# First aggregation pass of a four-layer graph network moved into the build of its count matrix, one tile per turn

**Profiler page.** One profiled execution on the slowest core, in us unless ns is written; L12 is line 12 of the kernel. 1 busy time (PEld: TensorE's weight loads), 2 busy tenths in 40 slices (PEclk: granted clock), 3 DMA queues, 4 the chain that ended last, 5 costly groups with the idle time before them and its releaser, 6 DMA issues.

```text
span 8117.2 us, 148281 instructions
## 1 busy us (share of the span) xinstructions
PE 6157.8 (76%) x35779; PEld 4459.2 (55%) x35780; DVE 4622.0 (57%) x12390; ACT 2221.0 (27%) x5372; POOL 1863.2 (23%) x2226
## 2 busy tenths in 40 slices
PE   5466666799986899979999776666666746777776
PEld 4111111487876797858878565555454634444444
DVE  8899999512122212151111659898998565666666
ACT  0266666400000101020000134444442212333333
POOL 0100000000000000000000146656661006777750
PEclk9555555798988898979999989999998877777778
DMA  2244444354978693525555178888883004444431
GB/s 58 72 134 132 132 133 132 137 202 155 337 286 331 279 367 139 202 73 195 202 185 202 64 243 262 263 259 264 260 261 99 0 10 114 127 127 125 127 93 57
DMA packets 675537, 1387.77 MB, mean 171 GB/s; under 512 B 149277, under 2 KB 523085, under 8 KB 623818
## 3 DMA queue, kind: packets, MB, share of 16 engines
q1 hardware_dynamic: 565232, 1053.06, 36.9%
q0 software_dynamic: 107904, 330.32, 13.5%
q10 hardware_dynamic: 2178, 2.08, 0.1%
HBM read 1183.73 MB, written 202.18 MB: 171 GB/s over the span
## 4 chain that ended last, share of the span: by engine, by line
PE 41%; DVE 20%; issue 15%; DMA 10%; DVEq 5%; POOL 5%; ACT 2%; SPq 1%; ACTq 0%; POOLq 0%
PE bank L1049 24%; PE bank L1150 4%; DMA ACC<-joins_d 4%; PE bank L2011 4%; POOL X L1328 2%; DMA X<-kv_table,arena 2%; DVE arena L875 2%; DVE arena L902 2%; DVE ACC L2158 2%; POOL arena L1328 1%; PE bank L1131 1%; DMA arena<-kv_table,arena 1%; DVE arena L648 1%; ACT arena L871 1%; PE bank L1977 1%
## 5 line engine op out<-in xcount | busy, mean ns | idle before, releaser
L1049 PE MATMUL bank<-arena 128*128 128x384 bf16 (+2 forms) x9800 | 1340.7, 297 | 144.4 <-DVE arena L1021 114.4
L1096 DVE TENSOR_REDUCE node_max<-bank 128x128 f32<-128x384 f32 (+2 forms) x392 | 169.6, 433 | 2090.6 <-PE bank L1054 2090.6
L1049 PEld LDWEIGHTS bank<-arena 128*128 128x128 f16 x9800 | 1168.1, 145 | 301.6 <-DVE arena L1021 115.9
L1049 PE MATMUL bank<-arena,ACC 128*128 128x384 bf16 (+2 forms) x9800 | 1054.6, 269 | 99.0 <-DMA ACC<-joins_d 48.5
L856 PE MATMUL bank<-arena 128*128 128x392 f16 x1568 | 776.1, 504 | 387.6 <-DVE arena L875 240.0
L1049 PEld LDWEIGHTS bank<-arena,ACC 128*128 128x128 f16 x9800 | 957.0, 149 | 188.9 <-issue 54.0
L1174 ACT ACTIVATE arena<-bank 128x256 f32<-128x256 f32 (+3 forms) x600 | 202.9, 338 | 2644.5 <-PE bank L1131 2433.9
L1950 POOL DMA_INDIRECT arena<-xp_table,arena x832 | 839.5, 1009 | 264.2 <-issue 254.8
L871 ACT CAST arena<-bank 128x392 f16<-128x392 f32 x1568 | 751.2, 487 | 456.6 <-DVE arena L902 214.4
L1167 POOL COPY arena<-ACC 128x256 f32 (+3 forms) x250 | 80.6, 324 | 3358.6 <-DVE ACC L1100 2766.0
L2011 PE MATMUL bank<-arena 128*128 128x258 f32 x1664 | 665.7, 534 | 224.8 <-DVE ACC L2158 181.3
(11 more groups left out here) (423 smaller groups left out, 9238.5 us busy)
## 6 DMA issues: line engine op xcount, KB each, us to landing
arena<-counts_d SPq DMA_DIRECT2D x200, 1568.0 KB, 6.1
ACC<-counts_d SPq DMA_DIRECT2D x200, 1568.0 KB, 7.0
counts_d<-arena SPq DMA_DIRECT2D x1568, 98.0 KB, 1.7
arena<-seqb_d SPq DMA_DIRECT2D x105, 512.0 KB, 6.1
dlast<-q_table SPq DMA_DIRECT2D x278, 128.0 KB
X<-q_table SPq DMA_DIRECT2D x278, 128.0 KB
norm_work<-q_table SPq DMA_DIRECT2D x138, 128.0 KB
ACC<-q_table SPq DMA_DIRECT2D x138, 128.0 KB
```

The costliest lines, as they stand in the source:

```text
L1049: m = pe.matmul(got[:, 0:3 * w], weights[:, s, :], hsplit[:, s * 3 * w:(s + 1) * 3 * w], start=(s == 0), stop=(extra_rows and s == TILES - 1))
```

**Timings so far.**

- time before, median of 3: 8110.27 us (8105.77 to 8110.56)
- profiled execution, its own time: 8118.92 us
- its span: 8117.2 us
- TensorE busy: 76%
- VectorE busy: 57%
- ScalarE busy: 27%
- GpSimd busy: 23%
- granted TensorE clock, mean: 0.826 of full

**Task.**

```python
# N = 6250 nodes, E = 100000 edges, D = 256
def _gcn_layer(h, W, b, src, dst, norm, n_nodes):
    h = h @ W
    msg = h[src] * norm[:, None]
    out = jax.ops.segment_sum(msg, dst, num_segments=n_nodes)
    return out + b

# layer 0: six such layers, widths 256 -> 128, 64, 32, 64, 128, 256, with relu and a residual norm
# layer 1: one more of width 256; layer 2: attention over the edges; layer 3: graph attention and a gate
```

**Patch.** Dense 0 and the split go ahead of the build; the split features lie in X, which is loaded anew from the input during pass 5. From turn 50 on, SyncE, at visit 9 of a turn, loads one finished tile of counts (it first waits for the stores of the turn before), and in the next turn TensorE puts three of the tile's 49 matmuls behind each visit's product (four behind the last). VectorE sums the three parts of the tile one turn later, in two operations. Tiles 0 to 46 go this way. Tiles 47 and 48, the extra rows (read from SBUF) and a new step, which multiplies all 49 join matrices with the extra rows' result and adds the product to the accumulator, come after the last turn. The tables `lo_tab`, `hi_tab`, `extras` and `joins` get other places, and a table in setup (`dlast`) that had been made there is no longer made.

```diff
@@ tensor engine, the build
+        def tile0_matmul(pe, slot, s):
+            weights = A0[slot][:, 0:EXT * GPT // 2].bitcast(F16).rearrange("p (r s) -> p s r", s=TILES)
+            m = pe.matmul(bank[6 + slot][:, 0:W0], weights[:, s, :], hsplit0[:, s * W0:(s + 1) * W0], start=(s == 0),
+                          stop=(s == TILES - 1), skip_group_check=True)
+            if s == TILES - 1:
+                m.then_inc(agg_ready, 1)
...
+                    if tile is not None:
+                        if j == 0:
+                            pe.wait_ge(b_in[tile % 2], i * 16 + 16 * (tile // 2 + 1))
+                            if tile > 0:
+                                pe.wait_ge(acc_added, i * 2 + tile)
+                        for s in range(3 * j, 3 * j + 3 if j < U - 1 else TILES):
+                            tile0_matmul(pe, tile % 2, s)
...
+            with pe.Fori(0, FIRST // 2) as i:
                 for b in range(2):
+                    turn_(i, b, b, None)
+            turn_(0, FIRST, 0, None)
+            turn_(0, FIRST + 1, 1, 0)
+            with pe.Fori(0, (GTURNS - FIRST - 2) // 2) as i:
+                for b in range(2):
+                    turn_(i, FIRST + 2 + b, b, 1 + b)
+            for tile in range(GTURNS - FIRST - 1, TILES):
+                whole_tile(tile)
...
+            for g in range(-(-TILES // 4)):
+                if g >= 4:
+                    pe.wait_ge(join_added, g - 3)
+                for t in range(4 * g, min(4 * g + 4, TILES)):
+                    for s in range(3):
+                        part = hsplit0[:, (3 * TILES + s) * 128:(3 * TILES + s + 1) * 128]
+                        m = pe.matmul(bank[g % 4][:, (t % 4) * 128:(t % 4 + 1) * 128], joins_back[:, t, :], part, start=(s == 0),
+                                      stop=(s == 2))
+                m.then_inc(joined, 1)
@@ vector engine, in each turn from FIRST + 2 on
+                    if tile is not None and j == 4:
+                        m = summed(i, step, tile)
+                    if tile is not None and j == 6:
+                        st.reached(m)
+                        added(i, step, tile)
@@ sync engine, in each turn from FIRST on
                 for j in range(U):
+                    sp.wait_ge(current_set, i * (step * U) + (n * U + NSLOT + j + 1))
                     sp.dma_start(counts_d[ds(slot[j], P, GPT), :],
                                  current[:, j * EXT:(j + 1) * EXT]).then_inc(slot_out[j], 16)
+                    if tile is not None and j == 9:
+                        for k in range(U):
+                            sp.wait_ge(slot_out[k], i * (step * 16) + (n * 16 + 16))
+                        sp.sem_inc(tiles_asked, 1)
+                        if tile >= 2:
+                            sp.wait_ge(agg_ready, i * step + tile)
+                        sp.sem_inc(tiles_asked, 1)
+                        tile_in(i, step, tile)
@@ order of the stages, here of the scalar engine
-            build_scalar(act)
             dense_scalar(act, 0, D, ACT.Copy)
             split_scalar(act, 0, d_post, TP + 2)
+            build_scalar(act)
@@ ahead of dense 5
+            act.wait_ge(x_tail_set, 2)
+            act.dma_start(X[:, 0:(N // P) * D].rearrange("p (t d) -> p t d", d=D),
+                          a["x"][0:(N // P) * P, :].rearrange("(t p) d -> p t d", p=P)).then_inc(x_in, 16)
```

More of the change, by code:

```diff
@@ L300, in build_program @@
         d_ext = ACC[:, 4992:4992 + GT]
-        lo_tab = ACC[:, 6656:6656 + GT // 2].bitcast(F16)
-        hi_tab = ACC[:, 8320:8320 + GT]
+        lo_tab = dlast[:, 0:GT // 2].bitcast(F16)
+        hi_tab = arena[:, 13200:13200 + GT]
         lo_bits = ACC[:, 9984:9984 + GT]
-        extras = ACC[:, 9984:9984 + EXT * GPT // 2].bitcast(F16)
-        joins = ACC[:, 0:TILES * P // 2].bitcast(F16).rearrange("p (t n) -> p t n", t=TILES)
+        extras = X[:, 9600:9600 + EXT * GPT // 2].bitcast(F16)
+        joins = ACC[:, 6656:6656 + TILES * P // 2].bitcast(F16).rearrange("p (t n) -> p t n", t=TILES)
+        joins_back = arena[:, 0:TILES * P // 2].bitcast(F16).rearrange("p (t n) -> p t n", t=TILES)
         gsm = moments[:, :, :].rearrange("p t s -> p (t s)")
@@ L322, in build_program @@
         hsplit = arena[:, 0:9600].bitcast(BF16)
+        hsplit0 = X[:, 0:9600].bitcast(BF16)
+        A0 = [ACC[:, 6400:9600], ACC[:, 9600:12800]]
+        rest0 = [ACC[:, 9800 + k * 896:9800 + (k + 1) * 896] for k in range(2)]
         A3 = [arena[:, 9600:12800], ACC[:, 6400:9600], ACC[:, 9600:12800]]
@@ L365, in build_program @@
         pair_built = sem("pair_built")
+        joined = sem("joined")
+        join_added = sem("join_added")
+        tiles_asked = sem("tiles_asked")
         product_done = sem("product_done")
@@ L594, in setup_tensor @@
                     pe.transpose(bank[b][:, 0:P], edge_f[:, k, s * P:(s + 1) * P], ident[:, 0:P]).then_inc(setup_pe, 1)
[L596 to L600, removed]
         def setup_scalar(act):
@@ L693, in setup_vector @@
             v.wait_ge(setup_dve, 6 + 2 * VB)
-            v.wait_ge(setup_pe, 6 + 2 * VB)
             st.link(v.tensor_scalar(small[:, 25:26], small[:, 17:18], float(P - 1), None, ALU.is_equal))
[L696 to L702, removed]
         def gsetup_pool(pool):
@@ L835, in gsetup_vector @@
             v.wait_ge(bits_turned, 2)
-            v.memset(ACC[:, 9984 + 2401:9984 + 3136], 0.0).then_inc(bits_ready, 1)
             for b in range(4):
@@ L839, in gsetup_vector @@
                 st.link(v.tensor_copy(hi_tab[:, b * 512:b * 512 + n], bank[4 + b][:, 0:n]))
+            v.sem_inc(bits_ready, 1)
             v.wait_ge(lo_set, 4)
-        def build_tensor(pe):
+        FIRST = 50
+        W0 = 3 * 128
+        FILLED0 = [16 * (TILES - TILES // 2), 16 * (TILES // 2)]
+        def tile0_matmul(pe, slot, s):
[4 more added lines that the diff above has]
+                m.then_inc(agg_ready, 1)
@@ new lines, in build_tensor, with turn_, whole_tile @@
+        def build_tensor(pe):
+            def turn_(i, n, b, tile):
+                for j in range(U):
+                    at = n * U + j
+                    pe.wait_ge(pair_built, i * (2 * U) + (at + 1))
+                    if j % HALF == 0:
+                        pe.wait_ge(lo_built, i * 4 + (at // HALF + 1))
+                    pe.wait_ge(counts_staged, i * (2 * U) + (at + 1))
+                    if j == 0:
+                        pe.wait_ge(ext_kept, i * 2 + (n + 1))
+                    pe.matmul(bank[j % 4][:, 0:EXT], lo_now[:, j, :], hi_now[:, j, 0:EXT], start=True, stop=True)
+                    m = pe.matmul(bank[4 + b][:, 0:TILES], lo_now[:, j, :], hi_now[:, j, EXT:HW_], start=(j == 0),
+                                  stop=(j == U - 1), skip_group_check=True)
+                    m.then_inc(product_done, 1)
+                    if tile is not None:
+                        if j == 0:
+                            pe.wait_ge(b_in[tile % 2], i * 16 + 16 * (tile // 2 + 1))
[3 more added lines that the diff above has]
+                            tile0_matmul(pe, tile % 2, s)
+            def whole_tile(tile):
+                pe.wait_ge(b_in[tile % 2], 16 * (tile // 2 + 1))
+                pe.wait_ge(acc_added, tile)
+                for s in range(TILES):
+                    tile0_matmul(pe, tile % 2, s)
@@ L843, in build_tensor @@
             pe.sem_inc(agg_ready, 1)
-            pe.wait_ge(lo_set, 4)
             pe.wait_ge(pair_built, 1)
-            with pe.Fori(0, GTURNS // 2) as i:
+            pe.wait_ge(split_low, SPLITS)
+            with pe.Fori(0, FIRST // 2) as i:
                 for b in range(2):
[L848 to L859, removed]
+                    turn_(i, b, b, None)
@@ new lines, in build_tensor @@
+            turn_(0, FIRST, 0, None)
[5 more added lines that the diff above has]
+                whole_tile(tile)
+            pe.wait_ge(ext_kept, 2 + GTURNS)
+            pe.wait_ge(acc_added, TILES)
+            weights = extras.rearrange("p (r s) -> p s r", s=TILES)
+            for s in range(TILES):
+                m = pe.matmul(bank[6 + TILES % 2][:, 0:W0], weights[:, s, :], hsplit0[:, s * W0:(s + 1) * W0], start=(s == 0),
+                              stop=(s == TILES - 1))
@@ new lines, in build_tensor @@
+            m.then_inc(agg_ready, 1)
+            pe.wait_ge(acc_added, SEQ + 1)
+            pe.wait_ge(joins_out, 32)
+            pe.wait_ge(counts_staged, GV + 4)
+            for g in range(-(-TILES // 4)):
[7 more added lines that the diff above has]
+                m.then_inc(joined, 1)
@@ L863, in build_scalar @@
             act.sem_inc(ext_kept, 2)
-            act.wait_ge(bits_ready, 3)
+            act.wait_ge(bits_ready, 4)
             with act.Fori(0, GTURNS // 2) as i:
@@ L881, in build_low, with build_vector, turn_, summed @@
                             ALU.is_equal).then_inc(lo_built, 1)
-        def build_vector(v, regs):
+        def build_vector(v, st, regs):
+            def turn_(i, step, n, tile):
```

(129 more changed lines are left out.)

**Effect.** New time over old: 1.0036, so close to no change.

| | before | after |
|---|---|---|
| time, median of 14 | 8113.82 us (8105.77 to 8135.01) | 8143.34 us (8128.09 to 8164.69) |
| ratio, 95% interval | | 1.0036 [1.0027, 1.0045] |
| span of the profiled execution | 8117.2 us | 8136.4 us |
| first matmul of dense 1 (pass 0 is over) | 1977.4 us | 1978.8 us |
| a turn of the build, without and with a tile | 12.14 us | 12.14 and 19.96 us |

Slower by 0.36%, where 2.8% less was forecast. 19.96 us is the mean pitch of the tile loads in the merged turns (46 intervals from 1005.89 to 1923.87 us).

A forecast was written before the change was run, and what follows sets the result against it. VectorE paces the build, TensorE pass 0; a new circle sets the merged turns. Of 416 us removed, 55 left behind, 10 for dense 0 and 120 for the circle come off: 231 us gained, about 7880 us, range 7790 to 8000.

The forecast's parts named there:

- the size of that circle: Merged turns of the build: landing, visits, copy and add, next load take 14.7 us, 2.6 over the old turn, 120 us.
- From landing to the end of visit 9's add: In a merged turn: some ten TensorE visits of 0.67 us, about 6.7 us, then copy and add, 1.5 us.
- The load: In the merged turn's circle: the tile asked for at visit 9 lands 6.1 us later or more, put at 6.5 us.
- The clock: Merged turns: with TensorE three quarters busy, nearly full clock expected, as slices of 6 and 7 tenths show 0.9.
- The forecast's strongest way to the slower side: Merged turns stay at 1.2 GHz: turn 22.5 us, 490 us more, about 8250 us; slower overall given 0.05.
- Removed: Pass 0: 50 tiles of 8.13 us, 406 us, and about 10 us for first load and drain: 416 us.
- Left behind the last turn: After the build: tiles 47, 48 and extra rows 24 us, load and drain 8, split 4, joins 15 to 24; some 55.
- The join step: After the last turn: 147 join matmuls at most 0.163 us each, 15 to 24 us.
- Dense 0 and the split: Dense 0 at a lower clock costs perhaps 10 us more; the split of the extra rows takes 4 us.
- If loads came ahead of need: Merged turns: if loads land ahead of need, VectorE sets 13 us a turn and the time is about 7800 us.

**Why the prediction was wrong, and where it was right.**

**What set the outcome.** The merge takes 410 us of pass 0 from behind the build, but each of the 47 merged turns (those that carry a tile) takes 19.96 us in place of 12.14, which is 368 us, and 53 us of remaining work follow the last turn; 11 us were saved on dense 0 and the split. In the profiled executions pass 0 was over at 1978.8 us against 1977.4 us: the gain was given back whole. (The 0.36% by which the kernel became slower lies mostly in the stages behind, and its cause is open; see below.) What stretched the turn is a circle, not work. The next tile of counts was asked for at visit 9 of a turn's 16 and needed at the start of the next turn, so TensorE's and VectorE's visits up to that one, SyncE's part and the load of 7.5 us ran one after another. In the trace of the change TensorE stood idle 293.7 us until a tile had landed. Asking at visit 5, with no other edit, brought the turn to 14.54 us and the kernel to 7886.81 us; asking at visit 1 brought 13.03 us and 7817.01 us, 3.7% below the kernel before (interval 3.6% to 3.9%).

**The step that failed** is the size of that circle. The prediction named it, and put it at 6.7 us of visits, 1.5 us of copy and add and 6.5 us of load: 14.7 us, 120 us over 47 turns; it was 19.96 us, 368 us. The mechanism was right, its price was not. The difference of 5.3 us a turn, 247 us, is nearly all of the miss of 263 us. By terms:

- *From landing to the end of visit 9's add: 8.2 us forecast, 10.2 and 11.5 us in two turns on end, 11.1 us on the mean of all (19.96 less the two terms below).* This is the largest part. The visits were priced at full clock and 0.67 us. They take 0.72 us at full clock, but TensorE stands idle 6 us before each tile and starts at 1.2 GHz: two to five visits at 1.33 us, by these numbers some 1.2 to 3 us. And eight one-hots at visit 7, one instruction of 1.22 us, hold up VectorE's adds.
- *SyncE: nothing forecast, 1.4 us measured.* It issues the store of visit 9 (0.33 us), passes the waits for the stores of the turn before (the trace has seven of the source's 16, all met, 0.07 us apart), two increments and one more wait, and prepares the load.
- *The load: 6.5 us forecast, 7.5 us median.* The forecast took the 6.1 us that the page before shows for the loads into `arena`.

For the load the page before has a second line, for as many of the same size into `ACC`, which the forecast did not use:

```profile
ACC<-counts_d SPq DMA_DIRECT2D x200, 1568.0 KB, 7.0
```

With no 98 KB store about, loads of the kernel before took 6.0 us in pass 0 (median, 1640 to 1940 us) and 7.2 us between 2000 and 3000 us, in the passes that follow. Whether the stores on the same queue make it 7.5 us in the merged turns was not tried.

**The clock.** It was expected to be nearly full and was 0.85 in the merged turns. The forecast read this from slices of the page before with TensorE 6 and 7 tenths busy at 0.9; the same rows show 6 tenths at 0.5 in the build and 6 and 7 tenths at 0.7 near the end, so they did not settle it. The gap that the circle makes costs clock, and the slower visits lengthen the circle. With the tile asked for at visit 1 the gap was 1.2 us and the clock was 1.00. After each gap of 6 us TensorE started at 1.2 GHz and went to 2.4 GHz some visits later. This agrees with the Trainium skill, page "TensorE: Matmul & The Clock Gate", Part 1, by which the throttled clock is the default and activity releases it. The forecast's strongest way to the slower side, that the clock stays at 1.2 GHz throughout, did not happen.

**Not TensorE's work.** With two of three tile matmuls left out the merged turn was still 17.60 us, and TensorE waited 9 us for each load; had TensorE's work set the turn, it would have fallen to VectorE's 12.9 us (an estimate: 12.14 and two operations of 0.8 us together).

**What held.** Removed: 416 us forecast, 410 us in the trace (pass 0 from 1567.8 to 1977.4 us). Left behind the last turn: 55 us forecast, 53 us measured, which is luck in part. The join step was put at 15 to 24 us and took 8; but tiles 47 and 48 took 10.7 and 10.5 us in place of 8.1, and TensorE waited 6.0 and 6.8 us for them, where 8 us had been put for one load and a drain. Dense 0 and the split cost no more ahead of the build than behind it: the build's first matmul comes 55 us later (371.1 us against 316.4), and before the change 66 us lay between its last matmul (1501.6) and pass 0 (1567.8); 10 us more had been forecast. If loads came ahead of need, a turn of 13 us and a time of about 7800 us were named; asking at visit 1 gave 13.03 us and 7817.01 us.

**What stays open.** From dense 1 to the end, where the two kernels have almost the same code, the profiled execution took 6139.8 us before and 6157.6 us after. In the five further kernels built from the change it took 6160.9 to 6168.5 us. With 3 tiles merged in place of 47 the kernel took 8138.74 us, still 0.18% (0.08% to 0.28%) above the one before. So the measured loss of 0.36% lies mostly outside of the merged turns: the profiled executions differ by 19 us, and 18 of them come after pass 0. These 18 us are spread over the later stages: 5 us in dense 1 and pass 1, 6 us from the first attention layer's first gather to the last layer's, 7 us from there on. The later passes take their buffers in another order than before, and some tables lie elsewhere. Pass 5, in which X is loaded anew, is not longer (533.6 us against 534.0). What makes the later stages slower was not tried.

**What to carry to other kernels.**

When a load is moved into a loop, write down the circle from its landing to its next landing: work up to the point of asking, the issuing engine's own time, the load. If it is longer than the loop's turn, it is the new turn, however much room each engine has. Then ask as early as the data is ready and the buffer free: here that took the turn from 19.96 to 13.03 us. If such a circle leaves TensorE idle for some microseconds a turn, price its next visits at the lower clock; gaps of 6 us cost it here, gaps of 1.2 us did not.

**What the runs showed of the hardware.**

- On SyncE a wait that has long been met took 0.07 us, and stores in a row went out every 0.57 us. With the tile asked for at visit 1, SyncE waited for VectorE 0.8 us in 500 us of merged turns; in the change as timed, 281 us in 900 us.
- With the tile loads on the same queue the 98 KB stores landed after 5.9 us (median, 1300 to 1500 us of the kernel after), against 1.7 us in the kernel before. The build has 16 slots for them, and no wait of VectorE for a store shows among the waits of the merged turns.
- With the tile asked for at visit 5 the gaps were 2.3 us (mean) and the clock in the window 0.97, with some falls to 1.2 GHz behind a gap; with gaps of 1.2 us it was 1.00.
- With less work and longer gaps the clock fell further: 0.85 with all tile matmuls and gaps of 6 us in turns of 19.96 us, 0.70 with a third of them and gaps of 9 us in turns of 17.60 us.
